# Step sizes, B and C of a selective scan from half of the rows in two banks, with the first scan and the last sums block by block

## Chip, cores, metric

One Trainium2 chip, eight cores, each with one of eight images of 48 channels and 16 by 16 pixels. There is no traffic between the cores. The time is the device time of the slowest core in microseconds.

## What is computed

Four layers in a row: window attention with a kept top 16 and an MLP; channel attention behind a depthwise convolution; a selective scan in four directions; a sedenion mix with an MLP. The change is in the first norm of the second layer (`norm1`), in the third layer and at the start of the fourth. The third layer, cut:

```python
x0 = x.reshape(B, D, L); x1 = x.transpose(0, 1, 3, 2).reshape(B, D, L)
xs = jnp.stack([x0, x1, x0[..., ::-1], x1[..., ::-1]], axis=1)
x_dbl = jnp.einsum('bkdl,kcd->bkcl', xs, x_proj_weight)
dts, Bs, Cs = jnp.split(x_dbl, [R, R + N], axis=2)
dts = jnp.einsum('bkrl,kdr->bkdl', dts, dt_projs_weight)
delta = jax.nn.softplus(dts + dt_projs_bias[None, :, :, None])
def step(h, inp):
    u_t, d_t, B_t, C_t = inp
    h = jnp.exp(d_t[..., None] * A) * h + (d_t * u_t)[..., None] * B_t[:, :, None, :]
    return (h, jnp.einsum('bkdn,bkn->bkd', h, C_t))
```

The outputs of the four directions and a skip term are added, and a norm over the 48 channels follows. A norm is centre, mean of squares, one over the root with a correction step, scale and shift.

## The kernel before

A tile of 112 rows holds 48 channels of the image's upper half (rows 0 to 47) and of its lower half (rows 64 to 111); 128 columns are that half's pixels. `half_rows` names the two. Every engine has its own queue, written out by hand, and all order between engines is semaphores. There are eight PSUM banks of 512 columns (`bank[0]` to `bank[7]`).

**Norms.** `norm_scalar` (L264) squares on ScalarE (L268), waits for the variance matmul `norm_variance` (L262) and takes the root (L270). `norm_squares` (L274) makes the square on VectorE instead, as a copy (L277) and a product (L279); only the last norm, `norm3b`, uses it. For norm1 the centred values come from L569 and L572; ScalarE loads a table (L879) ahead of it. `keep_clock` (L452, the matmul is L455) multiplies idle data into a free bank while TensorE waits.

**Before the recurrence.** L1144 writes the layer's input `xb`, L1145 its transposed form `xbt`. `step_sizes` (L680) makes the step sizes of two directions for one pair: two matmuls over all 112 rows, one for each half's 128 output columns, into one bank; their weights for the other half are zero, the bias comes from a row of ones, and the transposed direction writes its columns in runs of eight (`along`, L390). `soft_plus` (L928) makes `delta` on ScalarE. `drive_size` (L1149) multiplies `delta` with `x_dup` on VectorE, which gives `du`. Both are cut into an upper and a lower part of fp32r in rows of their own (`dl_hl`, `du_hl`), which TensorE adds again while it replicates them (L727).

**The recurrence** runs over 12 chunks n, three for each of four directions in the order `TURN` = 0, 1, 3, 2; a chunk is two blocks of 256 steps on 128 rows (8 channels by 16 states). For each chunk TensorE replicates step sizes into one of three banks (6, 2, 3) and drives into one of two (7, 0) in `replicate` (L709). ScalarE makes the decay in place (`decays`, L944, two exponentials at L950). VectorE multiplies the drive with B (`drive_in`, L1178) and scans both blocks in one instruction (`scan`, L1194). GpSimd weighs the states with C (L403, called at L1311), VectorE does this for the last chunk (L1207). TensorE sums them (`sum_states`, L740), which in the transposed directions reads the weighed states column by column. B and C of a direction come from `replicate_bc` (L686): four matmuls over 112 rows into bank 4 or 5, in turn, copied to `rep` by ScalarE (L935), for the first direction by VectorE (B, L1167) and ScalarE (C, L962). TensorE's queue in loop n: replicate(n + 2), a `replicate_bc` at n = 0, 1 and 3, then sum_states(n - 2). VectorE's queue: drive 0, scan 0, drive 1, drive 2, scan 1, drive 3, scan 2 and so on. GpSimd makes the lower parts for the next direction (`lower_bits`, L1288) ahead of chunks 0, 2 and 5.

**The fourth layer** starts with L790, two clock-keeping products (L793) and the mix (L801), whose operands VectorE signs at L1223.

## Time and profile before

| | us |
|---|---|
| median of three runs | 101.02 (100.67 to 101.17) |
| profiled execution | 101.22 |
| its span, slowest core (3) | 99.4 |
| spans of the eight cores | 97.1 to 99.4 |
| TensorE busy | 90.1 (91%) |
| VectorE busy | 61.5 (62%) |
| ScalarE busy | 55.9 (56%) |
| GpSimd busy | 35.7 (36%) |

The span runs from the first to the last instruction; the time has what lies around it too. TensorE's share holds the clock-keeping products: they alone are 27.5 us. By its busy share TensorE would be the bound, yet most of that work waits for another engine or fills the time in which it waits. So the shares are read stage by stage: in the recurrence (about 61 to 82 us) VectorE is busy from end to end.

### The profile page before, as it was taken

How to read it: one execution, taken by the hardware profiler on the slowest of the kernel's cores; microseconds unless marked ns; L12 is line 12 of the kernel's file. 1: busy time of each engine (PE TensorE's matmuls, PEld its weight loads, DVE VectorE, ACT ScalarE, POOL GpSimd, SP SyncE). 2: the span in 40 equal slices, each digit the busy share in tenths (PEclk: the TensorE clock that was granted, in tenths of full speed). 3: DMA queues.
4: the chain of work that ended last, by engine and by line, in shares of the span. 5: the costliest groups of instructions: out<-in, count | busy, mean ns of one | idle time of the engine just before them, and what ended most of it. 6: DMA issues, size and time to landing. Idle time of an engine off the chain costs nothing.

```text
span 99.4 us, 1851 instructions; the slowest of 8 cores (97.1 to 99.4 us)
## 1 busy us (share of the span) xinstructions
PE 90.1 (91%) x666; PEld 56.5 (57%) x666; DVE 61.5 (62%) x182; ACT 55.9 (56%) x126; POOL 35.7 (36%) x53
## 2 busy tenths in 40 slices
PE   6999999999998899985999798889998999899880
PEld 2367422784766647532457378768655635467650
DVE  0053949995256181669910659999999991475421
ACT  5032660059829765463776489997844622373870
POOL 6980479700000030000000030999999870036000
PEclk9999999966999999999999999999999999999999
DMA  2979994000000000000000000000000000000000
GB/s 61 194 214 297 311 319 164 0 7 0 0 0 0 0 3 0 7 0 0 0 0 7 0 0 0 0 0 0 10 3 0 0 0 0 0 7 0 0 0 23
DMA packets 1015, 4.04 MB, mean 41 GB/s; under 512 B 119, under 2 KB 359, under 8 KB 1006
## 3 DMA queue, kind: packets, MB, share of 16 engines
q1 hardware_dynamic: 1006, 3.93, 14.1%
q8 instruction: 5, 0.08, 0.4%
q14 instruction: 4, 0.03, 0.1%
HBM read 3.87 MB, written 0.06 MB: 39 GB/s over the span
## 4 chain that ended last, share of the span: by engine, by line
PE 61%; DVE 13%; POOL 7%; ACT 7%; issue 5%; DMA 3%; POOLq 0%; DVEq 0%
PE bank L455 16%; PE bank L740 6%; POOL weighed L403 5%; PE bank L630 4%; DMA in_first<-w_first 3%; PE bank L592 3%; PE bank L262 3%; PE bank L506 3%; DVE state L1194 2%; DVE nmx L1129 2%; PE bank L801 2%; PE bank L515 2%; PE bank L504 2%; PE bank L658 2%; POOL dl_hl L1292 1%
## 5 line engine op out<-in xcount | busy, mean ns | idle before, releaser
L455 PE MATMUL bank<-idle 128*128 128x512 bf16 (+1 forms) x83 | 27.5, 438 | 1.2 <-DVE idle L992 1.0
L1194 DVE TENSOR_TENSOR_SCAN state<-bank,drive 128x512 f32<-128x512 f32 x12 | 14.4, 1209 | 0.0
L403 POOL TENSOR_TENSOR weighed<-state,rep 128x512 f32<-128x512 f32 x11 | 13.9, 1283 | 1.0 <-DVE state L1194 0.7
L455 PEld LDWEIGHTS bank<-idle 128*128 128x128 bf16 x83 | 8.3, 110 | 9.9 <-issue 4.6
L950 ACT ACTIVATE bank<-bank,a_col 128x256 f32<-128x256 f32 (+1 forms) x24 | 9.7, 445 | 5.0 <-PE bank L727 4.8
L740 PE MATMUL bank<-weighed,in_scan 128*64 128x128 f32 x96 | 10.1, 344 | 0.4 <-POOL weighed L403 0.4
L1285 POOL COPY x_dup<-xb 48x128 f32<-48x128 f32 x2 | 0.8, 394 | 20.4 <-DVE xb L1144 20.3
L1178 DVE TENSOR_TENSOR drive<-bank,rep 128x512 f32<-128x512 f32 x12 | 7.9, 665 | 0.0
L740 PEld LDWEIGHTS bank<-weighed,in_scan 128*64 128x64 f32 x96 | 5.9, 140 | 3.1 <-POOL weighed L403 1.1
L1278 POOL TENSOR_SCALAR xp<-scaled,halved,in_conv 48x128 f32<-48x128 f32 x2 | 1.0, 476 | 16.5 <-DVE scaled L290 16.4
L727 PE MATMUL bank<-dl_hl,selr 112*128 112x256 f32 x24 | 5.9, 327 | 0.7 <-DVE state L1194 0.4
L284 DVE TENSOR_TENSOR unit<-bank,root 112x128 f32<-112x128 f32 x6 | 1.8, 292 | 7.1 <-ACT root L270 7.1
L268 ACT ACTIVATE sq<-bank 112x128 f32<-112x128 f32 x5 | 1.4, 278 | 7.8 <-PE bank L462 3.0
L727 PEld LDWEIGHTS bank<-dl_hl,selr 112*128 112x128 f32 x24 | 3.6, 188 | 3.3 <-issue 1.9
L1129 DVE TENSOR_REDUCE nmx<-bank 128x2 f32<-128x512 f32 x8 | 5.1, 684 | 0.5 <-PE bank L619 0.5
L727 PE MATMUL bank<-du_hl,selr 112*128 112x256 f32 x24 | 4.9, 287 | 0.3 <-POOL du_hl L1295 0.3
L913 ACT ACTIVATE prob<-bank 128x512 f32<-128x512 f32 x8 | 4.8, 595 | 0.6 <-PE bank L658 0.5
L630 PE MATMUL bank<-prob,v 128*64 128x128 f32 x64 | 4.7, 282 | 0.0
L270 ACT ACTIVATE root<-bank,in_first 112x128 f32<-112x128 f32 x6 | 2.2, 368 | 3.6 <-PE bank L262 3.6
L848 ACT ACTIVATE wdt<-bank 112x512 f32<-112x512 f32 x1 | 0.6, 597 | 6.1 <-PE bank L515 6.1
L1139 DVE RECIPROCAL rden<-bank 112x128 f32<-112x128 f32 x1 | 1.0, 957 | 5.0 <-PE bank L674 5.0
L727 PEld LDWEIGHTS bank<-du_hl,selr 112*128 112x128 f32 x24 | 3.7, 189 | 0.5 <-POOL du_hl L1295 0.5
(222 smaller groups left out, 186.7 us busy)
## 6 DMA issues: line engine op xcount, KB each, us to landing
in_window<-w_window SPq DMA_DIRECT2D x1, 921.5 KB, 8.7
in_scan<-w_scan SPq DMA_DIRECT2D x1, 894.5 KB, 12.0
in_mix<-w_mix SPq DMA_DIRECT2D x1, 794.0 KB, 13.8
in_conv<-w_conv SPq DMA_DIRECT2D x1, 688.5 KB, 10.0
in_qk<-w_qk SPq DMA_DIRECT2D x1, 267.5 KB, 3.8
in_first<-w_first SPq DMA_DIRECT2D x1, 180.0 KB, 3.4
out<-o_sb SPq DMA_DIRECT2D x1, 56.0 KB, 1.6
in_step<-w_step SPq DMA_DIRECT2D x1, 31.5 KB
```

The lines of the kernel that those rows point to most:

```text
L262: pe.matmul(n.var, w("avg"), sq[:, n.n], start=True, stop=True).then_inc(N["var"], 1)
L403: return engine.tensor_tensor(weighed[:, n % NB, :, :], state[:, n % NB, :, :], c.unsqueeze(1).to_broadcast([128, CB, TOK]), ALU.mult)
L455: pe.matmul(bank[free][:, 0:quarters * 128], idle[:, :], idle[:, :].unsqueeze(1).to_broadcast([128, quarters, 128]), start=True, stop=True)
L506: mm = pe.matmul(o[u * WT:(u + 1) * WT, 0:S0W], qk_n[half_rows[t], u * WT:(u + 1) * WT], kx[half_rows[t], :, u * WT:(u + 1) * WT], start=n ...
L630: mm = pe.matmul(bank[AV1][n * HB:(n + 1) * HB, 0:HT], v1[:, m, h * HB:(h + 1) * HB], prob1[:, h % 3, m, n * HT:(n + 1) * HT], start=h == ...
L727: mm = pe.matmul(to[:, i * TOK:(i + 1) * TOK], selr[:, e * 128:(e + 1) * 128], (dl_hl, du_hl)[which][:, d, :], start=True, stop=True)
L740: mm = pe.matmul(bank[Y][z * HB:(z + 1) * HB, 0:HT], w("selc", all_rows, q * CB + i, HB), of_parity(weighed[:, n % NB, i, :], z, d % 2), s ...
L913: act.activation(prob1[:, h % 3, :, :].rearrange("p m n -> p (m n)"), bank[S2_BANK[h % 3]][:, :], ACT.Exp).then_inc(S["exp1"], 1)
L950: a = act.activation(decay_at(n)[:, part], decay_at(n)[:, part], ACT.Exp, scale=a_col[:, e:e + 1])
L1129: dve.tensor_reduce(nmx1[:, :, h], bank[h][:, :].rearrange("p (n m) -> p n m", n=2), AX.X, ALU.max, negate=True).then_inc(S["s1_max"], 1)
L1178: dve.tensor_tensor(drive[:, n % NB, :, :], bank[DU_BANK[n % 2]][:, :].rearrange("p (i n) -> p i n", i=CB), rep[:, d, 0, :].unsqueeze(1).t ...
L1194: dve.tensor_tensor_scan(flat[0], decay_at(n)[:, 0:CB * TOK][:, ::way], flat[1], 0.0, ALU.mult, ALU.add).then_inc(S["state_set"], 1)
```

## The change

- Step sizes: each half's matmul takes that half's 48 rows only, and writes a bank of its own (0 and 1 for pair 0, 2 and 3 for pair 1), contiguously. The bias is put in ahead by eight matmuls of seven rows, in place of two of four clock-keeping products; one more of these goes ahead of `xb`.
- `delta`, `du` and the split parts keep the order half by half; the transposed directions are put in order when TensorE reads them in `replicate` (`column_major`) and when B and C are copied (`copied_bc`).
- B and C: 48 rows each, halves to banks 4 and 5, for all four directions. Turn 1 goes ahead of replicate(2), turns 2 and 3 into loops 3 and 6; ScalarE's copies follow chunks 1, 4 and 7.
- Chunk 0: its second block's decay lies in bank 3, the scan is two instructions. replicate(2) waits for it.
- The second `drive_size` moves from VectorE to GpSimd. The upper part of the first `dl_hl` is a copy of `delta`, no second softplus.
- The last weighings (chunk 10 on GpSimd, 11 on VectorE) and their sums go block by block.
- norm1's square moves from ScalarE to VectorE. Clock-keeping products: one fewer ahead of the last sums, one fewer ahead of the mix.

```diff
@@ norms
-            norm_scalar(act, norm1)
+            norm_scalar(act, norm1, squares=False)
...
             dve.tensor_scalar(d_w1_g[:, :], w("d_w1"), halved[:, 5:6], None, ALU.mult).then_inc(S["d_w1_set"], 1)
+            norm_squares(dve, norm1, 1)
             dve.wait_ge(S["fc2_mm"], 1)
@@ helpers
+        def decay_block(n, i):
+            return (bank[DL_BANK[2]] if n == 0 and i else decay_at(n))[:, i * TOK:(i + 1) * TOK]
-        BC_BANK = (4, 5, 4, 5)
+        BC_BANK = 4
+        def by_half(first, at=0):
+            return psum[:, first * 512:(first + 2) * 512].rearrange("p (s n) -> p s n", s=2)[:, :, at:at + HT]
+        def column_major(ap):
+            return ap.rearrange("p (s w h) -> p w s h", s=2, w=SIDE)
+        def copied_bc(engine_copy, turn, which):
+            d = TURN[turn]
+            if d % 2:
+                dst = rep[:, d, which, :].rearrange("p (w s h) -> p s w h", s=2, w=SIDE)
+                return engine_copy(dst, by_half(BC_BANK, which * HT).rearrange("p s (w h) -> p s w h", w=SIDE))
+            return engine_copy(halves(rep[:, d, which, :]), by_half(BC_BANK, which * HT))
@@ TensorE
-            keep_clock(4, 6)
+            for pair in range(2):
+                for half in range(2):
+                    for odd in range(2):
+                        d = 2 * pair + odd
+                        pe.matmul(bank[2 * pair + half][odd * HB:(odd + 1) * HB, 0:HT], w("c_wdt", slice(0, RDT + 1), d, HB),
+                                  w("c_wx", slice(0, RDT + 1), d, R)[:, ONE:ONE + 1].to_broadcast([RDT + 1, HT]), start=True, stop=False)
+            keep_clock(2, 6)
...
             def step_sizes(pair, odd):
                 for half in range(2):
-                    mm = pe.matmul(along(bank[pair][odd * HB:(odd + 1) * HB, 0:TOK], half, odd), wdt[:, half, pair, odd * HB:(odd + 1) * HB],
-                                   (xb, xbt)[odd][:, :], start=True, stop=True)
+                    rows = half_rows[half]
+                    mm = pe.matmul(bank[2 * pair + half][odd * HB:(odd + 1) * HB, 0:HT], wdt[rows, half, pair, odd * HB:(odd + 1) * HB],
+                                   (xb, xbt)[odd][rows, :], start=False, stop=True)
...
-                        mm = pe.matmul(along(bank[BC_BANK[turn]][:, which * TOK:(which + 1) * TOK], half, d % 2),
-                                       wrep[:, (2 * half + which) * KDIR + d, :, :].rearrange("p a n -> p (a n)"), (xb, xbt)[d % 2][:, :], start=True, stop=True)
+                        rows = half_rows[half]
+                        mm = pe.matmul(bank[BC_BANK + half][:, which * HT:(which + 1) * HT],
+                                       wrep[rows, (2 * half + which) * KDIR + d, :, :].rearrange("p a n -> p (a n)"), (xb, xbt)[d % 2][rows, :], start=True, stop=True)
...
-            keep_clock(3, 6)
+            keep_clock(2, 6)
             pe.wait_ge(S["l1_out"], 1)
...
-                    elif n >= NDL:
-                        pe.wait_ge(S["state_set"], n - NDL + 1)
+                    elif n >= NDL - 1:
+                        pe.wait_ge(S["state_set"], n - NDL + 2 if n == NDL - 1 else n - NDL + 1)
+                    elif n == 0:
+                        pe.wait_ge(S["delta_set"], 2)
...
+                        steps_of = (dl_hl, du_hl)[which][:, d, :]
+                        mm = pe.matmul(to, selr[:, e * 128:(e + 1) * 128], column_major(steps_of) if d % 2 else steps_of, start=True, stop=True)
...
             for n in range(NCHUNK):
+                if n == 0:
+                    replicate_bc(1)
                 if n + 2 < NCHUNK:
                     replicate(n + 2)
-                if n in (0, 1, 3):
-                    replicate_bc((n + 3) // 2)
+                if n in (3, 6):
+                    replicate_bc(n // 3 + 1)
                 if n >= 2:
                     sum_states(n - 2)
                 if n == NCHUNK - 2:
-                    pe.wait_ge(S["bc_copied"], 2)
-                    keep_clock(3, BC_BANK[2])
-            keep_clock(2, BC_BANK[2])
+                    pe.wait_ge(S["state_set"], NCHUNK - 2)
+                    keep_clock(3, DL_BANK[0])
+            keep_clock(1, DL_BANK[0])
...
-            keep_clock(2, 0)
+            keep_clock(1, 0)
             pe.wait_ge(S["mix_in"], 16)
@@ ScalarE
-            act.activation(dl_hl[half_rows[0], 0, moving_steps(0)], bank[0][half_rows[0], moving_steps(0)], ACT.Softplus).then_inc(S["dl_hi"], 1)
+            act.wait_ge(S["delta_set"], 1)
+            act.activation(dl_hl[half_rows[0], 0, moving_steps(0)], delta[half_rows[0], 0, moving_steps(0)], ACT.Copy).then_inc(S["dl_hi"], 1)
...
-                elif n in (2, 4, 6):
-                    copy_bc(n // 2)
+                elif n in (1, 4, 7):
+                    copy_bc(n // 3 + 1)
@@ VectorE
-            drive_size(1)
+            def scan_first():
+                for i in range(CB):
+                    dve.wait_ge(S[("decay_first", "decay_set")[i]], 1)
+                    if i == 0:
+                        dve.wait_ge(S["drive_set"], 1)
+                    op = dve.tensor_tensor_scan(state[:, 0, i, :], decay_block(0, i), drive[:, 0, i, :], 0.0, ALU.mult, ALU.add)
+                op.then_inc(S["state_set"], 1)
...
-            weigh_states(dve, LAST, bank[BC_BANK[KDIR - 1]][:, TOK:2 * TOK]).then_inc(S["last_weighed"], 1)
+            for i in range(CB):
+                weigh_block(dve, LAST, i, by_half(BC_BANK, HT)).then_inc(S["last_weighed"], 1)
@@ GpSimd
+            pool.wait_ge(S["du_lo_first"], 1)
+            pool.wait_ge(S["delta_set"], 2)
+            pool.wait_ge(S["xdup_act"], 2)
+            pool.tensor_tensor(du[:, 1, :], x_dup[:, :], delta[:, 1, :], ALU.mult).then_inc(S["du_set"], 1)
+            pool.wait_ge(S["du_set"], 2)
             lower_bits(1)
...
+                if n < LAST - 1:
+                    weigh_states(pool, n, c).then_inc(S["weighed_set"], 1)
+                else:
+                    weigh_block(pool, n, 0, c).then_inc(S["weighed_first"], 1)
+                    pool.wait_ge(S["weighed_first"], 1)
+                    weigh_block(pool, n, 1, c).then_inc(S["weighed_set"], 1)
```

## Rows read from the trace of the kernel before

**Rows 1.** The cores; the page's granted clock in 40 slices.

```profile
core 1: 97.1 us, clock 1.000
...
core 3: 99.4 us, clock 0.981
...
PEclk9999999966999999999999999999999999999999
```

**Rows 2.** Timeline: recurrence's start (start us, us, engine, line, operation).

```profile
57.08 0.35 DVE L1145 TENSOR_TENSOR xbt<-bank,xa 112x128 f32<-112x128 f32 x1
...
58.18 0.39 ACT L930 ACTIVATE delta<-bank 112x256 f32<-112x256 f32 x1 [0.34 <-PE bank L682]
...
60.16 0.42 DVE L1167 COPY rep<-bank 128x256 f32<-128x256 f32 x1
...
60.83 0.68 DVE L1178 TENSOR_TENSOR drive<-bank,rep 128x512 f32<-128x512 f32 x1
...
61.55 1.22 DVE L1194 TENSOR_TENSOR_SCAN state<-bank,drive 128x512 f32<-128x512 f32 x1
...
62.69 1.26 DVE L1178 TENSOR_TENSOR drive<-bank,rep 128x512 f32<-128x512 f32 x2
...
63.87 1.21 DVE L1194 TENSOR_TENSOR_SCAN state<-bank,drive 128x512 f32<-128x512 f32 x1
```

**Rows 3.** Timeline: a scan, and the replication that waits for it.

```profile
65.58 1.21 DVE L1194 TENSOR_TENSOR_SCAN state<-bank,drive 128x512 f32<-128x512 f32 x1
...
66.85 0.51 PE L727 MATMUL bank<-dl_hl,selr 112*128 112x256 f32 x2 [0.36 <-DVE state L1194]
...
67.19 0.40 PE L727 MATMUL bank<-du_hl,selr 112*128 112x256 f32 x2
```

**Rows 4.** Timeline around norm1's square.

```profile
32.07 0.86 PE L572 MATMUL bank<-hid,a_w_c 128*112 128x128 f32 x6
...
32.35 1.28 ACT L879 ACT_TABLE_LOAD   x1
...
33.97 0.47 PE L262 MATMUL bank<-sq,in_first 112*112 112x128 f32 x2 [0.39 <-ACT sq L268]
```

**Rows 5.** Timeline around the fourth layer's second norm.

```profile
92.11 0.47 PE L805 MATMUL bank<-z,d_wp_c 112*112 112x128 f32 x2
...
93.29 0.47 PE L262 MATMUL bank<-sq,in_first 112*112 112x128 f32 x2 [0.27 <-DVE sq L279]
```

**Rows 6.** Timeline of TensorE: passes of 48 rows in four quadrants, then in two.

```profile
13.36 1.04 PE L506 MATMUL bank<-kx,qk_n 48*64 48x384 f32 x8
...
15.18 0.86 PE L506 MATMUL bank<-kx,qk_n 48*64 48x384 f32 x4
```

**Rows 7.** Timeline: GpSimd's first subtraction in the recurrence.

```profile
62.21 0.72 POOL L1292 TENSOR_TENSOR dl_hl<-delta,dl_hl 48x255 fp32r<-48x255 f32 x1 [4.06 <-ACT dl_hl L940]
```

**Rows 8.** Passes of L572, L695 (ns min/median/max), then a column-wise sum (timeline).

```profile
L572 PE MATMUL bank<-hid,a_w_c x6: 272/272/313, 32.1 to 32.7; 128*112 128x128 f32 x6
...
L695 PE MATMUL bank<-xbt,wrep x16: 270/275/275, 62.1 to 64.9; 112*128 112x128 f32 x16
...
70.96 1.08 PE L740 MATMUL bank<-weighed,in_scan 128*64 128x128 f32 x8
```

**Rows 9.** Timeline of the recurrence's end.

```profile
80.57 1.28 POOL L403 TENSOR_TENSOR weighed<-state,rep 128x512 f32<-128x512 f32 x1 [0.43 <-DVE state L1194]
...
81.56 0.61 PE L455 MATMUL bank<-idle 128*128 128x512 bf16 x2
...
81.64 0.69 DVE L403 TENSOR_TENSOR weighed<-state,bank 128x512 f32<-128x512 f32 x1
...
82.09 1.13 PE L740 MATMUL bank<-weighed,in_scan 128*64 128x128 f32 x16
```

**Rows 10.** Timeline ahead of the mix.

```profile
89.21 1.74 DVE L1223 TENSOR_TENSOR signed<-xn,bank 112x256 f32<-112x256 f32 x5
...
89.77 1.97 PE L801 MATMUL bank<-signed,in_mix 112*64 112x128 f32 x32
```

More of the change, by code:

```diff
@@ L225, in build @@
         o_sb = sb("o_sb", [R, HT])
-        bank = [ctx.enter_context(nc.psum_tensor(f"bank{i}", [128, 512], F32)) for i in range(8)]
+        psum = ctx.enter_context(nc.psum_tensor("psum", [128, 8 * 512], F32))
+        bank = [psum[:, i * 512:(i + 1) * 512] for i in range(8)]
         S = {name: sem(name) for name in (
@@ L397, in turned, with halves, weigh_block @@
             return ap.rearrange("p (r w) -> p w r", w=SIDE)
-        BC_BANK = (4, 5, 4, 5)
+        BC_BANK = 4
+        def by_half(first, at=0):
+            return psum[:, first * 512:(first + 2) * 512].rearrange("p (s n) -> p s n", s=2)[:, :, at:at + HT]
+        def halves(ap):
+            return ap.rearrange("p (s n) -> p s n", s=2)
+        def column_major(ap):
[6 more added lines that the diff above has]
+            return engine_copy(halves(rep[:, d, which, :]), by_half(BC_BANK, which * HT))
+        def weigh_block(engine, n, i, c):
+            weighed_i, state_i = weighed[:, n % NB, i, :], state[:, n % NB, i, :]
+            if n == LAST:
+                weighed_i, state_i = halves(weighed_i), halves(state_i)
+            return engine.tensor_tensor(weighed_i, state_i, c, ALU.mult)
         def weigh_states(engine, n, c):
@@ L1166, in _ @@
             dve.wait_ge(S["bc_mm"], 1)
-            dve.tensor_copy(rep[:, 0, 0, :], bank[BC_BANK[0]][:, 0:TOK]).then_inc(S["b_first"], 1)
-            drive_size(1)
+            copied_bc(dve.tensor_copy, 0, 0).then_inc(S["b_first"], 1)
             def drive_in(n):
@@ L1194, in scan @@
                 dve.tensor_tensor_scan(flat[0], decay_at(n)[:, 0:CB * TOK][:, ::way], flat[1], 0.0, ALU.mult, ALU.add).then_inc(S["state_set"], 1)
+            def scan_first():
[5 more added lines that the diff above has]
+                op.then_inc(S["state_set"], 1)
             drive_in(0)
-            scan(0)
+            scan_first()
             drive_in(1)
```

73 lines of the change are left out of this document (36 added, 37 removed).

## The prediction

> **What bounds the kernel now.** I read the cores first: the slowest, core 3, takes 99.4 us at a mean granted clock of 0.981, core 1 takes 97.1 at 1.000; core 3's clock fell once, near 22 us, and was full from then on [rows 1]. The profiled execution took 101.22 us, so 1.8 us lie outside the span, and it is 0.20 us above the median of the three runs (101.02). Then the chain that ended last and the timeline. The kernel is one dependent chain that changes engine every few tenths of a microsecond, except in the third layer's recurrence. There VectorE runs without a gap from the first scan to the last: a drive and a scan every 1.71 us, as between the scans that start at 63.87 and 65.58 [rows 2, 3]. An edit inside that stretch is worth something only if it shortens VectorE's own queue, moves its beginning, or shortens what follows the last scan. Outside it an edit is worth what it takes from the chain.
>
> **Norm1's square: -0.33 us.** Before, ScalarE squares the centred values, but it is loading a table from 32.35 to 33.63, while the centred values are complete at 32.07 + 0.86 = 32.93. The variance matmul starts at 33.97 [rows 4]. VectorE is idle there, and the fourth layer's second norm already goes this way (copy, then multiply): from the end of the centring matmul, 92.11 + 0.47 = 92.58, to the variance matmul, 93.29, it takes 0.71 us [rows 5]. So the variance starts at 32.93 + 0.71 = 33.64, 0.33 earlier. ScalarE's table is loaded by 33.63, so its root waits for the matmul as before. VectorE's residual add is now queued behind the square; it has the 0.47 us of the variance matmul and the root behind it to hide in. The clock-keeping matmuls that follow start after the variance and move with it. Bounds: 0.25 to 0.38 (start-up gaps of 0.04 either way).
>
> **Step sizes in four quadrants.** Each step-size matmul now takes 48 rows, the two halves of the image lie on different row groups and write different banks, and the bias is put in ahead by eight small products that replace two of the four clock-keeping ones during VectorE's reciprocal. The trace shows what row groups do for this very kind: eight passes of 48 rows in four quadrants take 1.04 us, four passes in two quadrants take 0.86 [rows 6], so the second half of the rows comes nearly free. The first pair is complete when its transposed half is; that half starts when xbt is written, 57.08 + 0.35 = 57.43, whatever the fill ahead of it does, and the softplus starts at 58.18, 0.75 later [rows 2]. Four passes of one column group become two slots of two: two slots of about 0.11 us less, -0.22. (Bounds 0 and -0.30.) The second softplus and the copy that makes dl_hl's upper half now run the other way round in cost: the copy waits for the softplus, about 0.1 us later relative to it, beside VectorE's product and its cast, which hide it.
>
> **GpSimd sizes the second drive: at most -0.34.** VectorE's queue before the first scan is copy of B 60.16, second drive size, drive 60.83, scan 61.55 [rows 2]. Without the second, the drive could start at the copy's end, 60.58, but it also needs its replicated du, of which PE's second half comes about 0.1 us later; I take -0.12. On GpSimd the product costs about 0.72 (a subtraction of 255 columns, [rows 7]), starts when VectorE has written its last lower half, and ends before GpSimd's next work, which starts at 62.21 only. It is wanted first by direction 3, several chunks on. Together with the step sizes the first scan starts at about 61.55 - 0.22 - 0.12 = 61.21. Splitting it into two blocks adds a start-up, about 0.04, and its two waits on ScalarE's exponentials cost nothing as long as these are ahead of the drive, which is the case in either kernel. It ends at 62.46 instead of 61.55 + 1.22 = 62.77: -0.31.
>
> **The new wait: +0.33.** Block 1 of chunk 0's decay now lies in the bank of chunk 2. So PE's replicate(2) must wait for the whole first scan, and du(2) is queued behind that wait. VectorE's order is scan 0, drive 1, drive 2, scan 1: drive 2 needs du(2). The price is in the later chunks, where replicate waits for a scan in the same way: the scan ends at 65.58 + 1.21 = 66.79, dl starts at 66.85, du ends at 67.19 + 0.40 = 67.59, so 0.80 from scan to du and 0.84 to the reader [rows 3]. Before, drive 2 starts 0.60 behind drive 1 (1.26 for two of 0.66), thus 62.69 + 0.60 = 63.29, 0.52 after the scan's end [rows 2]. Now it is 62.46 + 0.84 = 63.30. Scan 1 follows it by 0.58 and starts at 63.88; before, 63.87. What the head gained is given back: 0.0, with bounds of -0.31 (du(2) in time after all) and +0.15 (no gain upstream, and the wait in full).
>
> **B and C in two banks: 0.** Each of four replications goes from eight serial passes to four slots, about 0.43 us less of PE, and changes PE's tiling. None is waited for. But the third boundary's is moved into loop 6, between replicate(8) and a slow sum: PE needs 0.67 (two times 0.34, [rows 3]) for a replicate, about 1.01 for a column-wise sum [rows 8], and VectorE's period is 1.71, so this one replication of some 0.5 us is paid from slack. The slack is from du's end 67.59 to its drive, which starts 0.08 before the next scan's end (that overlap is seen between scan 0's end, 62.77, and drive 1, 62.69): the next scan starts at 65.58 + 1.71 = 67.29, and 67.29 + 1.21 - 0.08 = 68.42 leaves 0.83 [rows 2, 3]. It holds. ScalarE's copies for the transposed turns are two instead of one, in its idle time. The odd directions' steps are now read by PE in runs of eight. Nearest rows: L572 reads its operand in runs of eight and its passes take 272 ns at the median, no more than any other of 128 columns; the column-wise sums, which read single elements 32 apart, take 1.08 us for eight passes where the others take 1.13 for sixteen [rows 8, 9]. I take the first, as it is the same run length: 0.
> The transposed matmuls before wrote their bank in runs of eight too, and L695 with xbt takes 275 ns, as L572's 272 with contiguous rows [rows 8]; contiguous writes therefore gain nothing. The Trainium skill (SBUF — State Buffer, "Door 1: The DMA port swizzle") states that PSUM lines hold two fp32 values and that any non-contiguous access slows matmuls. By that rule the transposed half of the step sizes would gain more than I count; the trace does not agree.
>
> **The end of the recurrence: -0.20.** The last weighing on VectorE starts at 81.64 and takes 0.69, GpSimd's starts at 80.57 and takes 1.28, PE's two fills end the engine's time at about 82.09, and the last sixteen passes run from 82.09 to 82.09 + 1.13 = 83.22, one every (1.13 - 0.27) / 15 = 0.057 [rows 9], where 0.27 is one pass by itself [rows 8]. One fill fewer frees PE at about 81.85. GpSimd's two blocks of 256 at 0.64 (half) to 0.72 [rows 7] end at 81.93 to 82.09. The second block of sum 10 starts 0.05 later, and twelve passes (11 times 0.057, and 0.27) end at 82.88 to 83.04. VectorE's second block ends at about 81.64 + 0.34 + 0.42 = 82.40 and its four passes 0.05 + 3 times 0.057 + 0.27 later, at 82.89. So -0.18 to -0.34; I take -0.20, by GpSimd's row of the same length.
>
> **One fill fewer ahead of the mix: -0.08.** The first signed product ends about 89.21 + 0.42 = 89.63, PE starts at 89.77 behind its fills [rows 10]; the readiness, 89.68, now decides.
>
> **Sum:** -0.33 + 0.0 - 0.20 - 0.08 = -0.61 us. Against the profiled execution 101.22 - 0.61 = 100.6; against the median 100.4. I say 100.5, or 0.5 to 0.6% less. A measurement of this kernel tells about 0.5% from no change, so the forecast stands close to that line.
>
> **Rivals.**
> 1. The head's gain stays (du(2) comes in time, or PE's answer to the scan is quicker than in [rows 3]): another -0.31, 100.2. For it: the upstream gain is real, and everything behind is VectorE's own queue. Against: the wait is in PE's queue, in order.
> 2. Reading runs of eight is slow. If the odd replicates double (+0.44 each), loops 5 and 6 need 0.41 and 0.94 more than a period, 1.35 together, less the 0.83 of slack: VectorE stands for 0.5 us. 101.0. It decides from about +0.25 per replicate. For it: column-wise sums are twice as slow [rows 8, 9]; against: L572.
> 3. Row groups bring nothing here and GpSimd's blocks are as late as they can be: only the square and the fills remain, with the wait in full: -0.33 - 0.08 + 0.10, 100.8.
> 4. Slower: the clock. PE loses work and five fills between 54 and 90 us (step sizes and B, C in half the time, then a wait for the first scan). If PE's granted clock falls from 2.4 to 1.2 GHz in the recurrence, as it did near 22 us on the slowest core, a chunk needs a replicate and a sum (0.67 [rows 3] and 8 times 0.057) at half speed, 2.25, against 1.71, and, with 1.01 instead of the 0.46 in the column-wise directions, 3.36: 0.5 to 1.6 more per chunk. For two chunks that is 1.1 to 3.3, and I take 1.3: 101.8. Core 3 is 2.3 us behind core 1, of which such a fall is a part [rows 1]. It decides from 0.6 us of standing, about one chunk. Against: before, the clock was full in all of the recurrence [rows 1], although PE waits there too.
>
> **Chances.** Forecast 0.50, rival 1 0.14, rival 2 0.12, rival 3 0.13, rival 4 0.11. Around the forecast its terms' bounds reach from -0.45 to -0.85, and about six tenths of it lies beyond 0.5%: faster 0.30 + 0.14 + 0.02 = 0.46; slower 0.11; the rest, 0.43, within. The range goes from rival 1 less its spread, 99.9, to the lower half of rival 4, 101.6.
>
> **What would show it.** Norm1's variance matmul 0.7 us behind the centring one. The first softplus 0.5 rather than 0.75 behind xbt. The first scan at 61.2 less the 0.33 of norm1, a gap on VectorE before drive 2 whose releaser is PE's du, and scan 1 only as much earlier as norm1's gain. No gap on VectorE after that. The last sum ending 0.2 nearer to the last scan. Wrong if VectorE has no gap at drive 2 (rival 1), has gaps at drives 8 to 10 behind PE (rival 2), the passes of one step size follow each other serially (rival 3), or PE's clock falls after 55 us (rival 4).

## The result: 106.6 us, and the profile after

The kernel with the change takes **106.6 us**, the median of twelve runs (105.37 to 108.89), against 101.22 for the kernel before beside them: 5% slower, ratio 1.0504 with an interval of 1.0455 to 1.0553. The forecast was 100.5, with a range up to 101.6. The profiled execution took 107.62 us, 1.8 us of it outside the span. All times below are of all runs, while a ratio leaves out as disturbed those over 1.5% above the fastest of their own kernel or with one die well behind the other.

The page of the profile after: the slowest core's span, the engines' busy time, and TensorE's granted clock in 40 slices of 2.6 us.

```profile
span 105.8 us, 1880 instructions; the slowest of 8 cores (99.9 to 105.8 us)
...
PE 93.7 (89%) x677; PEld 59.2 (56%) x677; DVE 62.9 (59%) x185; ACT 55.7 (53%) x127; POOL 36.7 (35%) x55
...
PEclk9999998599999999955559999955555999999999
```

The engines' busy time hardly says where 6 us went: VectorE has 62.9 us, before 61.5. PEclk does. Before there was one dip near 22 us [rows 1]; on this core there are three, and the last covers most of the recurrence. The cores of the same execution (span, mean granted clock):

```profile
core 0: 101.3 us, clock 0.933
core 1: 99.9 us, clock 0.947
core 2: 101.8 us, clock 0.916
core 3: 103.4 us, clock 0.884
core 4: 100.2 us, clock 0.949
core 5: 105.8 us, clock 0.871
core 6: 102.9 us, clock 0.900
core 7: 100.9 us, clock 0.931
```

No core kept its clock, and the spans are in nearly the order of the clocks. On all eight the fall that matters is the same: from 2.4 to 1.2 GHz at 61.0 to 68.9 us, when the recurrence has just begun, for 6.8 us (core 4) to 20.5 us (core 3). Core 5 has another from 45 to 55 us. Over all runs, 89 of 96 cores of the kernel after have a mean clock under 0.96; of the kernel before, 21 of 416, in 18 of its 52 runs. A core is under 0.96 when it stood at half clock for more than some 8 us in all (2 x 0.04 x 97), so this count leaves short falls out.

What half the clock costs there is read from the chain of waits of core 1, the fastest (start, us, engine, buffer, line, instructions; L765 replicates, L779 sums).

```profile
61.33 1.22 DVE state L1238
...
62.59 1.23 PE psum L765 x4
...
67.18 1.05 PE psum L779 x8
68.23 1.15 PE psum L765 x4
69.38 1.05 PE psum L779 x8
70.44 1.15 PE psum L765 x4
71.59 1.06 PE psum L779 x8
...
74.99 0.67 PE psum L765 x4
75.66 1.01 PE psum L779 x8
```

Before, the chain in the recurrence was VectorE's own queue, a chunk in 1.71 us. Here it runs over TensorE: a sum of 1.05 us and a replication of 1.15 make 2.20 us a chunk, 0.49 more, as long as the clock is at half. The sums at 67.18 and 69.38 are of chunks 1 and 2, direction 0, and are row-wise; such a sum takes 0.61 at full clock (81.67 on this chain). At 74.99, at full clock again, the replication takes 0.67, and the sum behind it, a column-wise one, 1.01. On core 3, at half clock until 81.5 us, the column-wise sum at 78.59 takes 1.06: that kind costs nearly the same at either clock. VectorE, the bound before, now waits.

What TensorE did before its clock fell is in the windows of core 1. First before, then after (window, its length, TensorE's busy us and instructions, mean granted clock, DMA share, GB/s).

```profile
56.00:58.00 2.00, 1.73 (x16) 1.00 0.00 0
58.00:60.00 2.00, 2.00 (x22) 1.00 0.00 0
60.00:62.00 2.00, 1.70 (x14) 1.00 0.00 0
62.00:64.00 2.00, 2.00 (x20) 1.00 0.00 0
```

```profile
56.00:58.00 2.00, 1.10 (x10) 1.00 0.00 0
58.00:60.00 2.00, 1.35 (x19) 1.00 0.00 0
60.00:62.00 2.00, 1.41 (x8) 0.98 0.00 0
62.00:64.00 2.00, 1.41 (x6) 0.50 0.00 0
```

The clock falls just before 62. In the 6 us up to there TensorE was busy 5.43 us before and 3.86 after; with the fourth window, which after is already at half clock, it is 7.43 of 8 against 5.27. After, the first scan starts 0.6 us earlier (58.61 against 59.24), too little a shift to account for the 1.57 us that are missing before the fall. What is gone are B and C of the first two directions in half the time, one more wait, and fewer fills.

The steps that the prediction costed are there as well. The start of the recurrence on core 4, at full clock up to 66 us (timeline, rows as in [rows 2]):

```profile
55.52 0.35 DVE L1198 TENSOR_TENSOR xbt<-psum,xa 112x128 f32<-112x128 f32 x1
...
56.41 0.38 ACT L971 ACTIVATE delta<-psum 112x256 f32<-112x256 f32 x1
...
59.81 1.27 DVE L1245 TENSOR_TENSOR_SCAN state<-psum,drive 128x256 f32<-128x256 f32 x2
...
61.14 0.51 PE L765 MATMUL psum<-dl_hl,selr 112*128 112x256 f32 x2 [0.35 <-DVE state L1245]
...
61.92 0.69 DVE L1226 TENSOR_TENSOR drive<-psum,rep 128x512 f32<-128x512 f32 x1 [0.25 <-PE psum L765]
...
62.53 1.21 DVE L1238 TENSOR_TENSOR_SCAN state<-psum,drive 128x512 f32<-128x512 f32 x1
...
63.80 0.51 PE L765 MATMUL psum<-dl_hl,selr 112*128 112x256 f32 x2 [1.20 <-DVE state L1238]
```

The first softplus starts 56.41 - 55.87 = 0.54 us behind `xbt`. The two-block scan ends at 61.08, replicate(2) starts 0.06 later, drive 2 has the forecast gap in front of it with TensorE's result as releaser, and scan 1 starts 2.72 us behind scan 0. TensorE stands 1.20 us ahead of the next replication, which waits for scan 1. Norm1 on core 1, against [rows 4]:

```profile
29.64 0.86 PE L602 MATMUL psum<-hid,a_w_c 128*112 128x128 f32 x6
...
31.20 0.47 PE L263 MATMUL psum<-sq,in_first 112*112 112x128 f32 x2
```

### The profile page after: what moved, and what is told of

Same layout as the page of the kernel before. It is cut to its first block, busy times and chain, and to the rows that moved or that the text cites. A ratio compares the mean times of both kernels' runs of the same rounds, so it can differ in the third digit from the quotient of the medians.

```text
span 105.8 us, 1880 instructions; the slowest of 8 cores (99.9 to 105.8 us)
## 1 busy us (share of the span) xinstructions
PE 93.7 (89%) x677; PEld 59.2 (56%) x677; DVE 62.9 (59%) x185; ACT 55.7 (53%) x127; POOL 36.7 (35%) x55
## 4 chain that ended last, share of the span: by engine, by line
PE 69%; DVE 15%; ACT 8%; issue 5%; DVEq 0%; ACTq 0%
PE psum L485 12%; PE psum L779 9%; PE psum L765 8%; PE psum L660 7%; PE psum L622 3%; PE psum L688 3%; PE psum L263 3%; PE psum L536 2%; PE psum L733 2%; DVE nmx L1182 2%; PE psum L842 2%; PE psum L545 2%; ACT root L271 2%; PE psum L534 2%; ACT root L273 2%
## 5 line engine op out<-in xcount | busy, mean ns | idle before, releaser
L485 PE MATMUL psum<-idle 128*128 128x512 bf16 (+1 forms) x78 | 24.9, 413 | 1.7 <-DVE idle L1044 1.0
L1238 DVE TENSOR_TENSOR_SCAN state<-psum,drive 128x512 f32<-128x512 f32 x11 | 13.2, 1209 | 0.0
L485 PEld LDWEIGHTS psum<-idle 128*128 128x128 bf16 x78 | 7.3, 105 | 9.6 <-issue 4.0
L999 ACT ACTIVATE psum<-psum,a_col 128x256 f32<-128x256 f32 (+1 forms) x24 | 9.6, 449 | 3.8 <-PE psum L765 3.8
L779 PE MATMUL psum<-weighed,in_scan 128*64 128x128 f32 x96 | 11.2, 371 | 0.0
L1226 DVE TENSOR_TENSOR drive<-psum,rep 128x512 f32<-128x512 f32 x12 | 8.1, 677 | 4.1 <-issue 2.9
L765 PE MATMUL psum<-dl_hl,selr 112*128 112x256 f32 x24 | 7.3, 394 | 2.8 <-DVE state L1238 1.5
L779 PEld LDWEIGHTS psum<-weighed,in_scan 128*64 128x64 f32 x96 | 7.0, 169 | 2.6 <-issue 1.3
L765 PEld LDWEIGHTS psum<-dl_hl,selr 112*128 112x128 f32 x24 | 4.6, 240 | 5.7 <-issue 3.1
L660 PE MATMUL psum<-prob,v 128*64 128x128 f32 x64 | 7.3, 390 | 0.0
L765 PE MATMUL psum<-du_hl,selr 112*128 112x256 f32 x24 | 6.1, 345 | 0.0
L765 PEld LDWEIGHTS psum<-du_hl,selr 112*128 112x128 f32 x24 | 4.9, 248 | 0.2 <-POOL du_hl L1348 0.2
```

The costliest lines, as they stand in the source:

```text
L485: pe.matmul(bank[free][:, 0:quarters * 128], idle[:, :], idle[:, :].unsqueeze(1).to_broadcast([128, quarters, 128]), start=True, stop=True)
L660: mm = pe.matmul(bank[AV1][n * HB:(n + 1) * HB, 0:HT], v1[:, m, h * HB:(h + 1) * HB], prob1[:, h % 3, m, n * HT:(n + 1) * HT], start=h == ...
L765: mm = pe.matmul(to, selr[:, e * 128:(e + 1) * 128], column_major(steps_of) if d % 2 else steps_of, start=True, stop=True)
L779: mm = pe.matmul(bank[Y][z * HB:(z + 1) * HB, 0:HT], w("selc", all_rows, q * CB + i, HB), of_parity(weighed[:, n % NB, i, :], z, d % 2), s ...
L999: a = act.activation(decay_block(n, i)[:, part], decay_block(n, i)[:, part], ACT.Exp, scale=a_col[:, e:e + 1])
L1226: dve.tensor_tensor(drive[:, n % NB, :, :], bank[DU_BANK[n % 2]][:, :].rearrange("p (i n) -> p i n", i=CB), rep[:, d, 0, :].unsqueeze(1).t ...
```

## Experiments

| kernel | runs | median us (range) | ratio to before (interval) | cores with clock under 0.96 |
|---|---|---|---|---|
| before | 52 | 101.06 (99.66 to 104.91) | | 21 of 416 |
| after | 12 | 106.6 (105.37 to 108.89) | 1.0504 (1.0455 to 1.0553) | 89 of 96 |
| e1_fills | 10 | 100.82 (100.42 to 101.13) | 0.9987 (0.9961 to 1.0013) | 0 of 80 |
| p2_bc | 4 | 107.7 (104.82 to 108.56) | | 28 of 32 |
| p4_scan | 4 | 103.73 (101.41 to 105.87) | | 3 of 32 |
| p1_square | 4 | 104.06 (103.1 to 104.31) | 1.0295 (1.0218 to 1.0373) | 4 of 32 |
| e3_nowait | 12 | 100.35 (99.36 to 103.48) | 0.9967 (0.9911 to 1.0024) | 3 of 96 |
| q2_rows | 2 | 102.16 (101.95, 102.38) | 1.0162 (1.0036 to 1.0288) | 0 of 16 |
| q1_order | 6 | 104.28 (102.57 to 105.39) | | 24 of 48 |
| p3_steps | 10 | 100.94 (100.17 to 103.01) | 1.0031 (0.9982 to 1.008) | 2 of 80 |
| q3_twice | 5 | 106.02 (104.14 to 106.55) | 1.0584 (1.0478 to 1.069) | 23 of 40 |
| f1_before_scan | 3 | 104.94 (104.92 to 105.44) | 1.0501 (1.0372 to 1.063) | 22 of 24 |
| f2_loop1 | 3 | 102.13 (101.45 to 102.89) | 1.0198 (1.008 to 1.0316) | 5 of 24 |
| e4_attention | 12 | 100.22 (99.17 to 100.61) | 0.9964 (0.9915 to 1.0014) | 0 of 96 |

The experiments q3_twice, f1_before_scan, f2_loop1 and e4_attention ran on one chip, the other experiments on another. The kernel before had a median of 100.86 on the first (17 runs, 5 of them over 102.5) and 101.09 on the second (35 runs, 13 over 102.5).

What the profile after suggests: the work that left TensorE's queue at the start of the recurrence had kept its clock. Rivals: the B and C part costs time by itself (its strided copies, its place in the queue), or the new wait does.

**e1_fills: give the work back as idle products.** The kernel after, with ten more products on idle data where TensorE waits.

```diff
             replicate_bc(0)
+            keep_clock(4, 7)
...
                     replicate_bc(1)
+                    pe.wait_ge(S["drive_set"], 1)
+                    keep_clock(2, 7)
...
+                if n == 1:
+                    pe.wait_ge(S["drive_set"], 3)
+                    keep_clock(4, 7)
```

> The changed kernel with ten clock-keeping products put where TensorE waits at the recurrence's start: four behind the first B and C, two ahead of replicate(2), four behind replicate(3), all into bank 7 while it is free. Theory A (the granted clock fell because TensorE had too little work at the recurrence's start, and the fall is the whole loss): clock 0.98 to 1.00 on all cores, VectorE without a gap behind TensorE after scan 1, time 100.6 to 101.2. Theory B (the clock fell for the 48-row matmuls or the fills removed ahead of xb, that is for what lies before the first scan): clock still 0.87 to 0.95, time 105 to 107. Theory C (the clock is a side effect and the waits in the queues are the loss): clock full and still above 103.

No core has a clock under 0.96 now, in the profiled execution none falls after 25 us, and 5.8 us are back: with everything else of the change in place, ten products that compute nothing decide between 106.6 and 100.8. What is left is a kernel that can't be told from the one before. At full clock its cores have a median span of 96.9 us, those of before 97.2: the change's own steps are worth 0.3 us at full clock.

The same kernel shows the end of the recurrence undisturbed. Timeline of its core 2, then of core 1 of the kernel before (the last two scans, the last sums, the signed products, the mix):

```profile
77.07 2.32 DVE L1244 TENSOR_TENSOR_SCAN state<-psum,drive 128x512 f32<-128x512 f32 x2
...
79.72 1.13 PE L780 MATMUL psum<-weighed,in_scan 128*64 128x128 f32 x16
...
86.82 1.75 DVE L1282 TENSOR_TENSOR signed<-xn,psum 112x256 f32<-112x256 f32 x5
...
87.39 1.97 PE L848 MATMUL psum<-signed,in_mix 112*64 112x128 f32 x32 [0.25 <-DVE signed L1282]
```

```profile
76.97 2.32 DVE L1194 TENSOR_TENSOR_SCAN state<-bank,drive 128x512 f32<-128x512 f32 x2
...
79.76 1.13 PE L740 MATMUL bank<-weighed,in_scan 128*64 128x128 f32 x16
...
86.87 1.74 DVE L1223 TENSOR_TENSOR signed<-xn,bank 112x256 f32<-112x256 f32 x5
...
87.43 1.97 PE L801 MATMUL bank<-signed,in_mix 112*64 112x128 f32 x32
```

From the last scan's end to the last sum's end it is 80.85 - 79.39 = 1.46 us against 80.89 - 79.29 = 1.60. From the signed products to the mix it is 0.57 against 0.56.

**The parts alone.** Four kernels are the kernel before with one part each. p2_bc has the B and C part:

```diff
-        BC_BANK = (4, 5, 4, 5)
+        BC_BANK = 4
...
                 for which in range(2):
                     for half in range(2):
+                        rows = half_rows[half]
-                        ... (xb, xbt)[d % 2][:, :] ...
+                        ... (xb, xbt)[d % 2][rows, :] ...
...
+                if n == 0:
+                    replicate_bc(1)
                 if n + 2 < NCHUNK:
                     replicate(n + 2)
-                if n in (0, 1, 3):
-                    replicate_bc((n + 3) // 2)
+                if n in (3, 6):
+                    replicate_bc(n // 3 + 1)
```

> The kernel before with the B and C part alone: 48 rows in banks 4 and 5, turn 1 ahead of replicate(2), turns 2 and 3 in loops 3 and 6, the copies behind chunks 1, 4 and 7; one scan, step sizes, fills and norm1 as before. If the missing work of B and C (half the passes' time, and none in loop 1) lets the clock fall: clock below 0.96 on several cores and 103 to 107. If the wait of replicate(2) or the step sizes are needed for it: clock as before, 100.8 to 101.5.

A loss of the whole size is here: 107.7 us, and 28 of 32 cores are under 0.96. In the profiled execution all eight fall, at 61.9 to 64.7 us, for 10.2 to 20.5 us. It is the part that the prediction costed at 0.

p4_scan has the first scan in two blocks and the wait of replicate(2):

```diff
-                    elif n >= NDL:
-                        pe.wait_ge(S["state_set"], n - NDL + 1)
+                    elif n >= NDL - 1:
+                        pe.wait_ge(S["state_set"], n - NDL + 2 if n == NDL - 1 else n - NDL + 1)
...
-            scan(0)
+            scan_first()
```

> The kernel before with chunk 0's second block in chunk 2's bank, the first scan in two instructions and replicate(2) waiting for it; nothing else. By the prediction's step (the wait costs 0.33, the second start-up 0.04): 101.5 to 101.7 with the clock as before, scan 1 some 2.7 us behind scan 0 instead of 2.32. If this wait is what lets the clock fall: clock below 0.96 on several cores and over 103.

Its cores at full clock have 97.6 us, 0.4 more than before; 0.37 was forecast (0.04 and 0.33). From scan 0 to scan 1 it is 62.03 - 59.31 = 2.72 us on core 3, against 63.87 - 61.55 = 2.32 [rows 2]. In three of its four runs one core falls as well; in the profiled one that is core 7, from 46 to 56 us and again from 66.6 to 70. The median of 103.73 is mostly that: the run without such a core took 101.41. Falls of single cores are seen in 18 of 52 runs of the kernel before too, so these three are not put down to the edit.

p1_square has norm1's square on VectorE:

```diff
-            norm_scalar(act, norm1)
+            norm_scalar(act, norm1, squares=False)
...
+            norm_squares(dve, norm1, 1)
```

> The kernel before with norm1's square on VectorE alone. By the prediction's step: the variance matmul 0.33 nearer to the centring one, 100.8 to 101.0, clock as before. If something downstream takes it back: 101.2.

At full clock it has 96.8 us, 0.4 less, with 0.33 forecast. Yet its four runs take 103.1 to 104.31 us: in each, one of the eight cores has a clock of 0.933 to 0.949, and the slowest core sets the time. In the profiled one that core falls from 46 to 56 us, in the second layer's attention. The ratio of 1.0295 sets these four runs against runs of the kernel before without such a core. But 18 of the 52 runs of the kernel before have one to three cores at 0.933 to 0.950, and take 103.12 to 104.91 us: like against like, nothing is left of the 3%. Four runs of four is more than 18 of 52 would let one expect, but four runs don't show that the edit makes such falls more frequent, and in the ten runs of e1_fills, which has the same square, none falls so. What lets a single core fall there, before or after the edit, stays open.

p3_steps has the step sizes:

```diff
-                    mm = pe.matmul(along(bank[pair][...], half, odd), wdt[:, half, pair, ...],
-                                   (xb, xbt)[odd][:, :], start=True, stop=True)
+                    mm = pe.matmul(bank[2 * pair + half][...], wdt[rows, half, pair, ...],
+                                   (xb, xbt)[odd][rows, :], start=False, stop=True)
...
-                                       (dl_hl, du_hl)[which][:, d, :], start=True, stop=True)
+                                       column_major((dl_hl, du_hl)[which][:, d, :]) if d % 2 else (dl_hl, du_hl)[which][:, d, :], ...)
```

> The kernel before with the step-size part alone: bias put in ahead instead of two fills, one fill fewer ahead of xb, 48 rows in two banks, order by halves read in runs of eight. By the prediction's step the first softplus comes 0.22 nearer to xbt and the first scan with it: 100.8 to 101.0 with the clock as before. If this part lets the clock fall: under 0.96 on several cores, over 103. If runs of eight are slow: replicates of the odd directions above 0.8 us instead of 0.67.

96.9 us at full clock, 0.3 less, with 0.22 forecast. It takes work from TensorE as well, ahead of the recurrence, and only 2 of 80 cores are under 0.96: it matters where the work is taken. It also decides rival 2. The replications of the transposed direction, which read in runs of eight (timeline of core 2, TensorE):

```profile
66.65 0.51 PE L745 MATMUL psum<-dl_hl,selr 112*128 112x256 f32 x2
```

They take 0.51 us for the step sizes (the next one, at 67.94, too), as the others do [rows 3].

**What of the B and C part is it?** Three things changed together: the time, the rows of a pass, and the order. q2_rows is p2_bc with all 112 rows, same banks and order; the weights of the other half are zero there and add nothing.

```diff
                     for half in range(2):
-                        rows = half_rows[half]
+                        rows = slice(0, R)
```

> The kernel before with the B and C part as in p2_bc (two banks, turn 1 ahead of replicate(2), turns 2 and 3 in loops 3 and 6), but with all 112 rows in each matmul, so that its eight passes follow each other as before. If the places of B and C decide (no work in loop 1, where TensorE waits for scan 1): clock falls as in p2_bc, 103 to 108. If the halved passes decide: clock as before, 101 to 101.5.

None of 16 cores is under 0.96, against 28 of 32. But the clock isn't untouched: in the profiled execution two of the eight cores, 1 and 7, fall at 66.4 and 66.2 us for 3.4 us each, too short for the count. Core 1's windows:

```profile
66.00:68.00 2.00, 1.82 (x9) 0.60 0.00 0
68.00:70.00 2.00, 2.00 (x14) 0.55 0.00 0
```

The order, the banks and the strided copies are all still in it, so none of these brings the long falls of p2_bc, which differs from this kernel in the rows alone. Whether they bring the short ones is not shown. They are not free either: 102.16 us is 1.6% above before, part of it these falls (cores 1 and 7 span 100.6 and 100.3 us, the one core at full clock 97.8). With two runs I don't split that further. TensorE's rows of core 5, first B and C of turn 1, then the step sizes of chunk 4 behind their wait:

```profile
59.73 1.13 PE L713 MATMUL psum<-xbt,wrep 112*128 112x128 f32 x8 [0.22 <-ACT rep L953]
...
63.25 0.50 PE L745 MATMUL psum<-dl_hl,selr 112*128 112x256 f32 x2 [0.98 <-DVE state L1222]
```

q3_twice is p2_bc with each 48-row pass issued twice, so that the time is back and the rows are not.

```diff
-                for which in range(2):
+                for which in (0, 0, 1, 1):
                     for half in range(2):
```

> The kernel before with the B and C part as in p2_bc, but each 48-row matmul issued twice into the same place, so that B and C keep TensorE as long as the serial 112-row passes did. If what counts is how long TensorE works: nearly no falls, 101.5 to 102.5 as with 112 rows. If the 48-row passes count for less than 112-row ones whatever their time: falls in the recurrence on most cores, 104 to 108.

```profile
59.60 1.16 PE L713 MATMUL psum<-xbt,wrep 48*128 48x128 f32 x16 [0.22 <-ACT rep L953]
...
63.35 0.51 PE L745 MATMUL psum<-dl_hl,selr 112*128 112x256 f32 x2 [1.21 <-DVE state L1222]
```

Sixteen passes of 48 rows take 1.16 us, eight of 112 rows took 1.13. But 23 of 40 cores are under 0.96, against none of 16. So the time looks like a part of it (28 of 32 with half as many passes), and the rows point to being another: 48-row passes of the same duration held the clock less well here than 112-row passes. That is an indication and not shown, for four reasons. In the profiled execution three cores are under 0.96, and one of them fell in the attention, as p1_square's did, so 23 is more than the recurrence's own share. In the recurrence two cores of eight fell, for 10.2 and 6.8 us, where q2_rows had two of eight too, for 3.4 us. The wait ahead of chunk 4's replication is 1.21 us here and 0.98 in q2_rows. And q2_rows has two runs, on another chip than the five of q3_twice.

The Trainium skill (TensorE: Matmul & The Clock Gate, "Part 1: The HAM clock gate") has the clock set by how busy TensorE has been. The windows of core 1 above agree with it, 3.86 us busy up to the fall against 5.43. By that rule alone q3_twice would keep its clock as q2_rows does. It did not, and where the two differ the measurement decides, with the reservations just named on what makes the difference.

q1_order is the kernel after with B and C of turns 2 and 3 made in loops 1 and 3, as before, instead of 3 and 6.

```diff
-                if n in (3, 6):
-                    replicate_bc(n // 3 + 1)
+                if n in (1, 3):
+                    replicate_bc((n + 3) // 2)
...
-                elif n in (1, 4, 7):
-                    copy_bc(n // 3 + 1)
+                elif n in (1, 2, 4):
+                    copy_bc((n + 3) // 2 - (n == 1))
```

> The changed kernel with 48 rows and two banks, but turns 2 and 3 of B and C in loops 1 and 3, ScalarE's copies behind chunks 1, 2 and 4; no fill added. If the places decide: clock 0.98 to 1.00 on nearly all cores, 100.7 to 101.5. If the halved passes and the removed fills decide: falls on most cores in the recurrence, 104 or more; between these if both take part.

Half of the cores are still under 0.96. 0.5 us of work moved to the early loops helps, and isn't enough: in the profiled execution five cores fall at 58.8 to 60.8 us.

**Where do the products have to stand?** f1_before_scan and f2_loop1 are e1_fills with only the four products ahead of the first scan, or only the four of loop 1.

```diff
             replicate_bc(0)
+            keep_clock(4, 7)
```

> The changed kernel with only the four clock-keeping products behind the first B and C, ahead of the first replicate. If this one place (0.9 us of waiting) decides: clock as in e1_fills, 101. If every place adds its part: some cores fall, fewer than the changed kernel's, 102 to 105.

```diff
+                if n == 1:
+                    pe.wait_ge(S["drive_set"], 3)
+                    keep_clock(4, 7)
```

> The changed kernel with only the four clock-keeping products in loop 1, behind replicate(3), where TensorE waits 1.2 us for scan 1. If this one place decides: clock as in e1_fills, 101. If every place adds its part: some cores fall, 102 to 105. In the changed kernel most cores fall at 60 to 64 us, so near or ahead of this place: I expect the fill before the scan to help more.

Four products ahead of the scan change next to nothing in the number of cores under 0.96, 22 of 24. The same four in loop 1, in the 1.2 us in which TensorE stands for scan 1, leave 5 of 24. The traces show what each does. In f1_before_scan all eight cores still fall, at 63.1 to 64.8 us, for 6.8 to 20.5 us. In f2_loop1 two cores fall ahead of the products, at 58.9 and 60.9 us, and both are back at full clock 6.8 us later; the other six don't fall in the recurrence. So neither place is enough by itself on all cores; e3_nowait below has these two alone. The windows of f1_before_scan's core 5 show what happens without the products in loop 1 (columns as above):

```profile
60.00:62.00 2.00, 1.29 (x8) 1.00 0.00 0
62.00:64.00 2.00, 1.37 (x12) 0.99 0.00 0
64.00:66.00 2.00, 1.80 (x10) 0.50 0.00 0
66.00:68.00 2.00, 2.00 (x16) 0.50 0.03 8
```

After two windows with 1.29 and 1.37 us of work the clock is at half, and it stays there though TensorE is busy for 1.80 and then all of the next 2 us. On this core it lasts 13.6 us, until 77.6, with TensorE busy in all of the windows from 66 on. At half clock TensorE is the bound and doesn't wait, and yet its clock comes back late; why a fall lasts 6.8 us on one core and 20.5 on another stays open. Two more of e1_fills' products stand at drive 1. With all ten, none of 80 cores is under 0.96.

**e3_nowait: drop the step that gave the head's gain back.** e1_fills with chunk 0's scan whole, so that replicate(2) waits for nothing; nine products instead of ten, four behind the first B and C, five in loop 1.

```diff
-            return (bank[DL_BANK[2]] if n == 0 and i else decay_at(n))[:, i * TOK:(i + 1) * TOK]
+            return decay_at(n)[:, i * TOK:(i + 1) * TOK]
...
-                    elif n >= NDL - 1:
-                        pe.wait_ge(S["state_set"], n - NDL + 2 if n == NDL - 1 else n - NDL + 1)
+                    elif n >= NDL:
+                        pe.wait_ge(S["state_set"], n - NDL + 1)
...
-                    pe.wait_ge(S["drive_set"], 1)
-                    keep_clock(2, 7)
...
-                    keep_clock(4, 7)
+                    keep_clock(5, 7)
...
-            scan_first()
+            scan(0)
```

> The changed kernel with eleven more clock-keeping products in bank 7 (four behind the first B and C, two groups merged into five behind replicate(3)... the pair ahead of replicate(2) is left out, so nine in all), and with chunk 0 as it was before the change: one scan, its decay in one bank, no wait of replicate(2) for it. Prediction's step on the wait: VectorE has no gap before drive 2, scan 1 comes 2.3 us behind scan 0 instead of 2.7, and the time is 0.3 to 0.4 below the filled kernel with the wait, 100.4 to 100.6. If the clock falls again for the pair left out: 103 or more. If something else is late next behind the wait: 100.8.

VectorE on core 2 (timeline):

```profile
58.89 1.22 DVE L1240 TENSOR_TENSOR_SCAN state<-psum,drive 128x512 f32<-128x512 f32 x1
60.03 1.26 DVE L1228 TENSOR_TENSOR drive<-psum,rep 128x512 f32<-128x512 f32 x2
61.21 1.21 DVE L1240 TENSOR_TENSOR_SCAN state<-psum,drive 128x512 f32<-128x512 f32 x1
```

Scan 0 to scan 1 is 61.21 - 58.89 = 2.32 us again, without a gap at drive 2, and the span at full clock is 96.6, 0.3 less than with the wait. Three of 96 cores are under 0.96.

**e4_attention: and keep the clock in the attention.** e3_nowait with four more products in the second layer, where p1_square's core fell.

```diff
+                if m:
+                    keep_clock(1, 0)
                 pe.wait_ge(S["split3"], m + 1)
...
+                        pe.wait_ge(S["s1_max"], 1)
+                        keep_clock(2, 0)
                         less_maximum(0)
...
+                    pe.wait_ge(S["s1_max"], 4)
+                    keep_clock(1, 3)
                     less_maximum(1)
```

> e3_nowait with four more clock-keeping products in the second layer's attention (one between the two groups of transposes, two ahead of the first maximum's transposes, one ahead of the second's), where single cores fell at 46 to 56 us. If such falls come from the waits there: none left below 0.96 and no run above 101, median 100.2 to 100.4, every run within 0.7. If not: about one run in four still at 102 to 104, median as e3_nowait, 100.35; if the products are in the way of the attention: 100.6.

It has the lowest median, on a chip where the kernel before is 0.2 us faster too. None of its 96 cores has a clock under 0.96, and none of its twelve runs is over 101 us, where 5 of 17 of the kernel before on the same chip are over 102.5. By the ratio, 0.9964, it still can't be told from before: what it has above it is chiefly that it is steadier. That the four products in the attention make it so is not shown: e3_nowait had such a core in 3 of 12 runs, but on the other chip, and e1_fills, without these products, in none of ten. At full clock it has 96.4 us against 97.1.

## Why the prediction was wrong

**The step that failed** is "B and C in two banks: 0". Its argument, that each replication takes about 0.43 us less of TensorE and none is waited for, is true as far as it goes: in p2_bc the first scan starts 4.46 us behind `xbt`, as before. It looked at the wrong side. The work that went was what TensorE did beside the chain, and it held the clock. Done alone the part takes the kernel from 101.1 to 107.7 us. The fills that were replaced or dropped had been costed as time only, too.

**Rival 4 named the mechanism** and got a chance of 0.11 and a price of 1.3 us. Against it the prediction had held that "before, the clock was full in all of the recurrence [rows 1], although PE waits there too". That row tells what the old load held; the change took a part of that load away, so the row could not speak for the new one. p2_bc lacks a part of this load and loses its clock; q2_rows, where the same passes have their length back, has no long fall, and e1_fills, where idle products take their place, has none. So the load was the cause. The price was off in three ways:
- Length: "two chunks" were taken. The fall lasts 6.8 to 20.5 us, and at 2.20 us a chunk that is 3 to 9 chunks.
- Per chunk: 0.5 to 1.6 us was right at its lower end, 0.49. The upper end doubled the column-wise sum, which takes 1.06 us at half and 1.01 at full clock.
- Number of cores: the time is that of the slowest of eight. On core 1 the fall costs 99.9 - 96.9 = 3.0 us of span, on core 5, with the one in the attention and a dip near 20 us besides, 105.8 - 96.9 = 8.9.

**The other steps**, each read at full clock:
- Norm1's square: variance 31.20 - 30.50 = 0.70 us behind the centring products, forecast 0.71. Right.
- Step sizes: softplus 0.54 us behind `xbt`, forecast 0.5, before 0.75. Right.
- Head up to scan 0: -0.34 was forecast (step sizes -0.22, the drive size on GpSimd -0.12). Measured from `xbt` to scan 0 it is 59.81 - 55.52 = 4.29 us, against 61.55 - 57.08 = 4.47 [rows 2]: -0.18. The step sizes alone account for that: in p3_steps it is 59.16 - 54.91 = 4.25 on core 2. No gain shows from the drive size, which no run had by itself; drive 0 stands 0.21 us for TensorE's replicated drives (core 4, at 59.02), so part of the time by which VectorE's queue is shorter goes into waiting.
- The new wait: the gap at drive 2 is there and scan 1 comes 0.40 us later after scan 0 (forecast 0.37). Right, and rival 1 was false. But with half of the head's gain missing, the head lost 0.2 instead of coming out even.
- End of the recurrence: -0.14, forecast -0.20.
- Mix: 0.57 us from the signed products to L848 in e1_fills, 0.56 before; forecast -0.08. In e1_fills TensorE stands 0.25 us for VectorE's product and starts the mix no earlier: the data, forecast 0.47 us behind the first signed product's start, is there only at about 0.57, so a fill fewer became idle time.
- Rival 2: false, by p3_steps. Rival 3: the four-quadrant passes do overlap, by the 0.54.

Together the terms as measured, -0.35 (before core 1's own 1.05 to 0.70) - 0.18 + 0.40 - 0.14 + 0, are -0.27 us, and the spans at full clock say -0.3: half of the -0.61 forecast, and less than can be told from no change.

## What to carry to other kernels

Work of TensorE beside the critical path is not free to remove: before taking it away, read in the windows of the trace how busy TensorE is ahead of each stage that waits for it, and price a fall of the clock there for all cores, since the slowest sets the time. If the work has to go, put idle products into the same wait, and look where: four in the 1.2 us in which TensorE stood for scan 1 kept most cores from a long fall, the same four a few microseconds earlier kept hardly any. Before a slow run is put down to an edit, look how often the kernel before has such runs. A row of the kernel before that shows a full clock is evidence for the load of before, not for a smaller one.

## What the runs showed of the hardware

- With 48 rows for 112 in B and C's passes (p2_bc against q2_rows, no other difference), 28 of 32 cores are under 0.96 against 0 of 16. With the 48-row passes doubled, 1.16 us against 1.13, it is 23 of 40, some of them in another stage and on another chip: an indication that the rows count beside the time, not shown.
- A clock that has fallen can stay at half although TensorE is busy without a pause: 13.6 us on core 5 of f1_before_scan, the windows from 66 to 76 us all with 2.00 of 2 us. On the eight cores of the kernel after a fall lasts 6.8 to 20.5 us.
- Column-wise sums (single elements, 32 apart) take 1.06 us for eight passes at half clock and 1.01 at full clock; row-wise ones 1.05 and 0.61, a replication 1.15 and 0.67.
- Single cores fall at 45 to 46 us, in the attention, for 10.2 us (p1_square, p4_scan, q3_twice, the kernel after). The kernel before has cores with the clock that this gives, 0.933 to 0.950, in 18 of 52 runs. Why is open.
